# Slot sums of three attention layers on TensorE in two PSUM banks, tile ends after the next tile's logits, packed loop counters

### What does this kernel compute?

```python
# transformer convolution
logits = jnp.einsum('ehd,ehd->eh', q[dst], k[src]) / jnp.sqrt(jnp.float32(D))
seg_max = jax.ops.segment_max(logits, dst, num_segments=n)
expv = jnp.exp(logits - seg_max[dst])
denom = jax.ops.segment_sum(expv, dst, num_segments=n)
attn = expv / denom[dst]
agg = jax.ops.segment_sum(attn[:, :, None] * v[src], dst, num_segments=n)
out = agg.reshape(n, HID) + (x @ Wskip + bskip)
h = jax.nn.gelu(out, approximate=False)
...
# GAT convolution
e = jax.nn.leaky_relu(el[src] + er[dst], 0.2)
m = jax.ops.segment_max(e, dst, num_segments=n)
...
ex = jnp.exp(e - m[dst])
ssum = jax.ops.segment_sum(ex, dst, num_segments=n)
a = ex / ssum[dst]
rst = jax.ops.segment_sum(feat[src] * a[..., None], dst, num_segments=n)
```

### What does the change do?

In the GAT layers too, the sum over the slots is now made on TensorE; the reduction and the tile `red` are gone. `work` has three buffers, and the sums go to two PSUM banks in turn. The add of a chunk's sum to the accumulator stands in the next chunk's `weigh`, behind the multiplication of the rows, and is ordered by a new semaphore `added`; the second chunk of a tile copies instead of adding, so the accumulator needs no memset. `end_tile` stands behind the logits of the next tile's first chunk, and `finish_tile` at place 0 of TensorE before the sums of the first two chunks. The six counters of a tile are packed into two words, which are taken apart by shifts and masks.

The diff, cut to its core:

```diff
-            st.do(v.tensor_copy(kp["sched"][:, PAIRS, 0:T], per[:, 2, :]))
-            st.do(v.tensor_tensor(kp["sched"][:, TAIL, 0:T], per[:, 1, :], per[:, 2, :], ALU.subtract))
+            st.do(v.tensor_copy(kp["sched"][:, COUNT, 0:T], per[:, 0, :]))
...
+            st.do(v.tensor_tensor(cum[:, RECORDS, :], cum[:, RECORDS, :], cum[:, USES, :], ALU.subtract))
+            st.do(v.tensor_copy(kp["sched"][:, TAILS, 1:T + 1], cum[:, RECORDS, :]))
+            st.do(v.scalar_tensor_tensor(kp["sched"][:, CODE, 1:T + 1], cum[:, USES, :], float(1 << TAIL_BITS),
+                                         cum[:, RECORDS, :], ALU.mult, ALU.add))
...
-CHUNKS, RECORDS, USES, PAIRS, TAIL, TAILS = range(6)
+CHUNKS, RECORDS, USES, COUNT, CODE, TAILS = range(6)
+TAIL_BITS = 5
...
-        self.chunks = read(CHUNKS, t, 0, CHUNKS_MAX)
-        self.records = read(RECORDS, t, 0, CHUNKS_MAX // 2)
-        self.before, self.tails = read(USES, t, 0, CHUNKS_MAX // 2), read(TAILS, t, 0, T)
-        self.pairs, self.tail = read(PAIRS, t, 1, E // RUN + 1), read(TAIL, t, 0, 1)
-        self.chunks_end = self.chunks + self.pairs * 2 + self.tail
+        code = read(CODE, t, 0, (CHUNKS_MAX // 2 << TAIL_BITS) + T)
+        count = read(COUNT, t, 2, E // S + 2)
+        self.before, self.pairs = code >> TAIL_BITS, count >> 1
+        self.tails, self.tail = code & ((1 << TAIL_BITS) - 1), count & 1
+        self.records = self.before + self.tails
+        self.chunks = self.before + self.records
+        self.chunks_end = self.chunks + count
...
-        acc, red = sb("acc", [P, F]), sb("red", [P, F])
-        work = sb("work", [P, S, F])
+        acc = sb("acc", [P, F])
+        work = [sb(f"work{b}", [P, S, F]) for b in range(3)]
         dots = sb("dots", [P, S, F]) if layer == "conv" else None
 
-        pe_sums = layer == "conv"
...
-        banks = [ctx.enter_context(nc.psum_tensor(f"{layer}_ps{k}", [P, 512], F32)) for k in range(6)]
-        ps_t, ps_h = (bank[:, 0:F].rearrange("p (k c) -> p k c", k=2) for bank in banks[0:2])
-        ps, ps_sum = banks[2:5], banks[5][:, 0:F]
+        banks = [ctx.enter_context(nc.psum_tensor(f"{layer}_ps{k}", [P, 512], F32)) for k in range(7 if nxt else 2)]
+        ps_sum = [bank[:, 0:F] for bank in banks[0:2]]
+        if nxt:
+            ps_t, ps_h = (bank[:, 0:F].rearrange("p (k c) -> p k c", k=2) for bank in banks[2:4])
+            ps = banks[4:7]
...
                 sp.wait_ge(gathered[b], 16 + u * 16 * S)
+                sp.sem_inc(pace, 1)
                 sp.dma_start(index[b][:], record[:, 0, :].bitcast(I32)).then_inc(index_in[b], 16)
...
+            v.sem_inc(added, 2)
...
-            def add_sums(count):
-
-                v.wait_ge(summed, count)
-                return v.tensor_tensor(acc[:], acc[:], ps_sum, ALU.add)
-
             def weigh(st, w, a, b):
 
-                if pe_sums:
-                    if isinstance(a, int) and a == 0 and b == 0:
-                        st.do(v.memset(acc[:], 0.0))
-                    else:
-                        st.do(add_sums(w.chunk(a, b)))
-                u = w.uses(a, b)
-                v.wait_ge(probs_ready, w.chunk(a, b) + 1)
-                v.tensor_tensor(work[:].rearrange(per_head, h=H),
+
+                c = w.chunk(a, b)
+                first, second = (isinstance(a, int) and b == k for k in range(2))
+                v.wait_ge(probs_ready, c + 1)
+                v.tensor_tensor(work[b][:].rearrange(per_head, h=H),
                                 rows[b][:, :, values:values + F].rearrange(per_head, h=H),
                                 over_dims(prob[:, 0:S, :], D), ALU.mult).then_inc(released[b], 1)
                 st.add(v.tensor_copy(top[:], new_top[:]))
                 st.add(v.tensor_tensor(den[:], den[:], prob[:, S, :], ALU.mult))
                 st.add(v.tensor_reduce(part[:], prob[:, 0:S, :].rearrange("p s h -> p h s"), X, ALU.add))
-                st.add(v.tensor_tensor(acc[:].rearrange(as_heads, h=H), acc[:].rearrange(as_heads, h=H),
-                                       over_dims(prob[:, S, :], D), ALU.mult))
-                if not pe_sums:
-                    v.wait_ge(released[b], u + 2)
-                    st.add(v.tensor_reduce(red[:], work[:].rearrange("p s f -> p f s"), X, ALU.add))
+                if not first:
+                    v.wait_ge(summed, c)
+                    v.wait_ge(added, c + 1)
+                    if second:
+                        v.tensor_copy(acc[:], ps_sum[0]).then_inc(added, 1)
+                    else:
+                        v.tensor_tensor(acc[:], acc[:], ps_sum[0 if b == 1 else 1], ALU.add).then_inc(added, 1)
+                    v.wait_ge(added, c + 2)
+                    st.add(v.tensor_tensor(acc[:].rearrange(as_heads, h=H), acc[:].rearrange(as_heads, h=H),
+                                           over_dims(prob[:, S, :], D), ALU.mult))
                 st.wait()
-                ins = v.tensor_tensor(den[:], den[:], part[:], ALU.add)
-                if not pe_sums:
-                    st.add(ins)
-                    ins = v.tensor_tensor(acc[:], acc[:], red[:], ALU.add)
-                st.do(ins)
-
-            def softmax_sum(st, t):
-
+                st.do(v.tensor_tensor(den[:], den[:], part[:], ALU.add))
+
+            def softmax_sum(st, t, chunks):
+
+                v.wait_ge(summed, chunks)
+                v.wait_ge(added, chunks + 1)
+                v.tensor_tensor(acc[:], acc[:], ps_sum[1], ALU.add).then_inc(added, 1)
                 st.do(v.reciprocal(part[:], den[:]))
                 st.do(v.tensor_scalar(part[:], part[:], kp["has_edges"][:, bass.ds(t, 1)], None, ALU.mult))
+                v.wait_ge(added, chunks + 2)
                 return v.tensor_tensor(out[:].rearrange(as_heads, h=H), acc[:].rearrange(as_heads, h=H),
                                        over_dims(part[:], D), ALU.mult)
 
-            def end_tile(st, w, t):
-
-                if pe_sums:
-                    st.do(add_sums(w.chunks_end))
+            def end_tile(st, t, chunks):
+
                 if layer == "conv":
-                    st.do(softmax_sum(st, t))
+                    st.do(softmax_sum(st, t, chunks))
                     v.tensor_tensor(out[:], out[:], tile_of(kp["b"], t), ALU.add).then_inc(pre_gelu, 1)
                 elif layer == "gat1":
-                    st.do(softmax_sum(st, t))
+                    st.do(softmax_sum(st, t, chunks))
                     st.add(v.tensor_tensor(out[:], out[:], vec["L2_gnn_bias1"][:], ALU.add))
                     v.wait_ge(rows_ready, t + 1)
                     v.tensor_copy(cur[:], tile_of(kp["x"], t)).then_inc(new_x, 1)
...
             def tile(t, first):
-                base = START + PRO + END + (t - 1) * TILE if not first else START
-                hooks = 0 if first else HOOKS
+                base = START + PRO + (t - 1) * TILE if not first else START
                 w = Visit(v, kp, t)
                 st = Steps(v, steps, base + w.chunk(0, 0) * PER)
-                if not pe_sums:
-                    st.add(v.memset(acc[:], 0.0))
-                st.add(v.memset(den[:], 0.0))
                 st.add(v.memset(top[:], LOW))
                 st.add(v.tensor_copy(own[:] if layer == "conv" else own[:, 0:H],
                                      tile_of(kp["a"], t) if layer == "conv" else
                                      kp["er"][:, bass.ds(t, 1), 0:H].rearrange("p a h -> p (a h)")))
                 st.wait()
                 v.sem_inc(begun, 1)
-                assert st.n == PRO, (layer, 1, st.n)
-                for b in range(2):
+                logits(st, w, 0, 0)
+                if not first:
                     n = st.n
-                    logits(st, w, 0, b)
-                    PER_NOW = st.n - n
-                    if b == 1 and not first:
-                        finish_tile(st, t - 1, 1)
-                    n = st.n
-                    weigh(st, w, 0, b)
-                    PER_NOW += st.n - n
-                    assert PER_NOW == PER, (layer, 0, PER_NOW)
-                    if not first:
-                        finish_tile(st, t - 1, 0 if b == 0 else 2)
+                    end_tile(st, t - 1, w.chunks)
+                    v.sem_inc(ended, 1)
+                    assert st.n - n == END, (layer, 2, st.n - n)
+                st.do(v.memset(den[:], 0.0))
+                weigh(st, w, 0, 0)
                 if not first:
-                    assert st.n - PRO - 2 * PER == HOOKS, (layer, 3, st.n - PRO - 2 * PER)
+                    finish_tile(st, t - 1, 0)
+                logits(st, w, 0, 1)
+                if not first:
+                    finish_tile(st, t - 1, 1)
+                weigh(st, w, 0, 1)
+                if not first:
+                    finish_tile(st, t - 1, 2)
+                done = PRO if first else TILE
+                assert st.n == done + 2 * PER, (layer, 3, st.n, done, PER)
 
                 def chunk(w, a, b):
```

(49 more changed lines are left out.)

### Where does the old version spend its time?

The page is one execution under the profiler, slowest core; times in us unless marked ns, Lnnn a source line. Parts: engine busy times, 40 slices in busy tenths (PEclk is TensorE's granted clock), DMA queues, the critical chain, the costliest instruction groups (busy, mean ns, idle before and its releaser), DMA issues. The chain is left out here.

```text
span 9161.6 us, 93226 instructions
## 1 busy us (share of the span) xinstructions
PE 3544.1 (39%) x15280; PEld 2759.6 (30%) x15281; DVE 5672.5 (62%) x11971; ACT 1227.4 (13%) x2744; POOL 5154.9 (56%) x4985
## 2 busy tenths in 40 slices
PE   4008244444447777722222200000055555444454
PEld 3002133333336666611111100000044444444333
DVE  9562477877742222258888767777656666666644
ACT  1002011111111111100000000001112222222211
POOL 0021466665657777767777677777655555544500
PEclk6558566666668888855555555555567677777666
DMA  0211255555423333223333223333222322222200
GB/s 7 73 34 37 61 148 150 144 141 143 131 76 91 89 84 98 85 65 96 93 91 92 68 77 94 88 92 93 68 82 86 96 82 84 86 83 78 74 6 8
DMA packets 485776, 772.78 MB, mean 84 GB/s; under 512 B 296032, under 2 KB 316311, under 8 KB 481980
## 3 DMA queue, kind: packets, MB, share of 16 engines
q0 software_dynamic: 265504, 666.90, 26.3%
q10 hardware_dynamic: 19838, 70.21, 2.1%
q1 hardware_dynamic: 200345, 34.81, 2.0%
HBM read 822.37 MB, written 46.03 MB: 95 GB/s over the span
## 5 line engine op out<-in xcount | busy, mean ns | idle before, releaser
L787 POOL DMA_INDIRECT gat_rows<-scratch_gat,gat_index x1856 | 1858.2, 1001 | 623.8 <-issue 566.3
L1649 POOL DMA_INDIRECT m_rows<-scratch_gat,m_index x928 | 1085.3, 1169 | 905.7 <-DVE m_work L1938 621.8
L787 POOL DMA_INDIRECT conv_rows<-scratch_kv,conv_index x928 | 932.0, 1004 | 561.5 <-DVE conv_work L866 288.0
L1216 POOL DMA_INDIRECT rel_rows<-scratch_x,rel_index x928 | 926.9, 999 | 310.0 <-issue 275.5
L1072 PE MATMUL conv_ps<-conv_work,k_ident 128*128 128x256 f32 x1856 | 689.1, 551 | 996.8 <-DVE conv_work L866 996.8
L1072 PEld LDWEIGHTS conv_ps<-conv_work,k_ident 128*128 128x128 f32 x1856 | 526.3, 291 | 1160.1 <-DVE conv_work L866 1043.8
L876 DVE TENSOR_REDUCE gat_red<-gat_work 128x256 f32<-128x2048 f32 x232 | 832.8, 3590 | 0.0
L557 PE MATMUL gat_ps<-k_ident,gat_cur 128*128 128x128 f32 x100 | 34.4, 448 | 2030.4 <-DVEq L935 1233.6
L1702 PE MATMUL m_ps<-m_work,k_ident 128*128 128x256 f32 x1664 | 544.7, 502 | 377.2 <-DVE m_work L1938 377.2
L557 PEld LDWEIGHTS gat_ps<-k_ident,gat_cur 128*128 128x128 f32 x100 | 14.4, 203 | 2065.8 <-DVEq L935 1252.0
L1448 PE MATMUL rel_ps<-rel_factor,rel_rows 128*128 128x128 f32 x3712 | 554.9, 321 | 174.2 <-DMA rel_rows<-scratch_x,rel_index 174.1
(11 more groups left out here) (449 smaller groups left out, 7844.2 us busy)
## 6 DMA issues: line engine op xcount, KB each, us to landing
m_bc<-scratch_bc ACTq DMA_DIRECT2D x25, 2048.0 KB, 8.2
gat_rows<-scratch_gat,gat_index POOLq DMA_INDIRECT x1856, 2.6
conv_rows<-scratch_kv,conv_index POOLq DMA_INDIRECT x928, 3.1
rel_rows<-scratch_x,rel_index POOLq DMA_INDIRECT x928
m_rows<-scratch_gat,m_index POOLq DMA_INDIRECT x928, 2.6
scratch_runs<-e_runs_sb SPq DMA_DIRECT2D x1, 12890.6 KB
scratch_kv<-p_row ACTq DMA_DIRECT2D x25, 256.0 KB
gat_index<-scratch_slots SPq DMA_DIRECT2D x232, 4.0 KB
```

The costliest lines, as they stand in the source:

```text
L787: pool.indirect_dma_start(out=rows[b][:, s, :], out_offset=None, in_=table, in_offset=bass.IndirectOffsetOnAxis(ap=index[b][:, s:s + 1], a ...
L1216: pool.indirect_dma_start(out=rows[b][:, g, :], out_offset=None, in_=dr["x1"], in_offset=bass.IndirectOffsetOnAxis(ap=index[b][:, g:g + 1] ...
L1649: pool.indirect_dma_start(out=rows[b][:, s, :], out_offset=None, in_=dr["gat3"], in_offset=bass.IndirectOffsetOnAxis(ap=index[b][:, s:s + ...
```

### How long did it take before?

| | |
|---|---|
| Time, median of 3 runs | 9167.94 us |
| Profiled execution, its own time | 9163.31 us |
| Its span in the trace | 9161.6 us |
| Mean granted TensorE clock (share of full speed) | 0.650 |
| Busy: VectorE (DVE) | 5672.5 us, 62% |
| Busy: GpSimd (POOL) | 5154.9 us, 56% |
| Busy: TensorE matmuls (PE) | 3544.1 us, 39% |
| GAT reductions on VectorE (line 876) | 832.8 us, 232 of 3590 ns |
| Gathers of the GAT layers on POOL (line 787) | 1858.2 us busy, 1856 of 1001 ns, 623.8 us idle before them |
| Gathers of conv on POOL (line 787) | 932.0 us busy, 928 of 1004 ns, 561.5 us idle before them |
| Sums on TensorE in conv (line 1072) | 689.1 us busy in 1856 matmuls |

### What did the forecast say?

VectorE was taken to pace the transformer layer and POOL the GAT layers. Gains of 135 us and 45 us, less 6 us for the GAT layers' last sums, made 174 us, so 8994 us, range 8935 to 9085 us.

### What happened to the run time?

The edit saved 3.0% of the run time.

The changed kernel takes 8895.58 us, the median of 8 runs (8892.48 to 8898.29), against 9167.34 us for the kernel before in the same comparison. The ratio is 0.9703, with a 95% interval of 0.9692 to 0.9713.

A forecast was written before the change was run, and what follows sets the result against it.

The forecast's parts named there:

- the 4.4 us at a tile's start: Transformer layer, VectorE's issue gap before a tile's first memset; two counter loads for six should halve it, 2.2 us per tile.
- the two gaps at a tile's end: Transformer layer, VectorE per tile: 4.8 us before the TensorE sum's add, to vanish, and 4.4 us of issue, to halve.
- 0.4 us in each chunk: Transformer layer, VectorE: the add leaves its gap behind the exponential and the scaling waits for it; costs 1.9 us per tile.
- 0.3 us for the memset that goes: Transformer layer, VectorE: the accumulator's memset is gone, a gain of 0.3 us per tile.
- 135 forecast: Transformer layer: net gain 4.8 + 2.2 + 0.3 - 1.9 = 5.4 us per tile, about 135 us over 25 tiles.
- the 53.5 us for which POOL waits: GAT layers: POOL's waiting for VectorE, the most that removing 832.8 us of reductions can give back; 45 us counted.
- 6 us for the last sum on TensorE: End of each GAT layer: the last TensorE sum takes about 3 us longer than the reduction, 6 us in all.
- The way to the other side: Transformer layer waits and semaphores cost VectorE 1.6 us per chunk, TensorE's tile ends cost GAT 60 us: 9230 us; slower 0.06.

### Why was the prediction wrong?

The main cause of the measured gain is the packing of the six counters into two words, not the sums on TensorE. Put alone into the kernel before, it takes 9167.3 us to 8980.8 us, 186 of the 272 us; taken out of the changed kernel, it costs 141 us. In each of five stages, each of 25 tiles begins on VectorE with reading these counters. In the first layer VectorE stood still for 4.43 us there (97.4 us in 22 tiles) and with packed counters for 1.60 us (36.7 us in 23 tiles); 2.83 x 25 = 70.8 us, and that stage became 70.9 us shorter. One load is a sequencer instruction of 303 ns, with register operations of 183 ns around it (medians); there were 750 loads on VectorE and there are 250.

The second cause is the moved end of tile in the first layer. VectorE had waited 4.8 us per tile for the last sum of TensorE; with the end of tile put back there it waits 5.09 us, and the kernel takes 9008.2 us instead of 8895.6, 113 us more.

The forecast was 174 us of gain, the profiled executions differ by 270.6 us. Of the missing 97 us, 66 us lie in stages that the forecast left out, 26 us in the first layer and 5 us in the GAT layers. Point by point:

- *The prediction said that two loads in place of six halve the 4.4 us at a tile's start, and counted that in the first layer only, 55 us.* This is the step that failed. The code that reads the counters is shared by all stages. The relational layer and the fourth layer, which the prediction never named, fell by 27.8 and 37.0 us in the changed kernel, and by 28.4 and 36.9 us with the counters alone; with 1.5 us at the end these are the 66 us. In the first layer the size came out, 4.43 to 2.30 us or 2.13 us per tile, but by two effects that it had not seen: with packed counters alone the gap falls by 2.83 us, and the moved end of tile makes it 0.71 us longer.
- *It took the first layer to be paced by VectorE, with the two gaps at a tile's end as what can be won.* Right. The wait for TensorE (4.8 us per tile) went and the gap at the start shrank by 2.13 us. With the counters alone changed, and with the end of tile alone put back, the stage followed the gaps to within 1 us; with the six counters put back into the changed kernel it rose by 64 us where the gap makes 69.
- *It charged 0.4 us in each chunk for the add that leaves its gap and for the scaling behind it, 1.9 us per tile, less 0.3 us for the memset that goes.* Too much, and this is the 26 us of the first layer (161 us measured, 135 forecast): the two gaps make 4.8 + 2.1 = 6.9 us per tile and the stage gained 161.1 / 25 = 6.4 us, so that all the rest cost 0.5 us and not 1.6. For a chunk in the middle of a tile the charge was about right: from the start of its first product on VectorE to that of the next chunk it took 9.36 us with the old adds and takes 9.78 us with the new ones (medians of 42 chunks each, counters packed and tile end at its old place in both). But the first chunk of a tile now has neither an add nor a scaling and went from 9.23 to 8.81 us: the changed kernel has 87 scalings in 110 chunks, where the kernel before had one in every chunk. In the same pair of kernels the whole first layer differs by 20.3 us, 0.8 us per tile, and 0.5 us of that is a longer wait for TensorE (5.09 against 4.58 us), which the changed kernel does not have.
- *It said that POOL sets the pace of the GAT layers, so that taking 832.8 us of reductions off VectorE gives back no more than the 53.5 us for which POOL waits, and it counted 45, less 6 us for the last sum on TensorE at the end of each layer.* That POOL sets the pace is right; that the total fits (39 us counted, 43.9 us measured) is luck, as the credit went to the wrong part. With the reductions back on VectorE and all else as changed the kernel takes 8896.0 us, against 8895.6: once the counters are packed and the tile ends moved, the new sums are worth nothing. No run shows the 6 us either; with the reductions back the GAT layers take 1.0 us more and not less. The 53.5 us were also not all to be had: they are 58 waits, and 58 gaps of 0.3 us, 17.7 us, stand before these gathers in the changed kernel too, which leaves 36 us. The packed counters alone shorten the GAT layers by 47.0 us (POOL's waiting for VectorE falls to 15.7 us and its gaps of issue from 566.3 to 547.6 us); with six counters, the rest of the change shortens them by 31.3 us (20.6 us and 560.9 us). Either removes nearly all the waiting for VectorE, so the two do not add up. This is most of why the counters are worth 186 us from one side and 141 us from the other. Whether the 31.3 us come from the moved tile ends or from the sums on TensorE was not tried.
- *The way to the other side, dear register waits in each chunk and TensorE holding up the tile ends, had the change lose time.* Little of it showed: the whole of the change except the counters and the first layer's tile end costs 27 us (8980.8 to 9008.2 us), 20 of them in the first layer.

### What carries over to other kernels?

When a helper changes, list its callers before anything is costed: a change said to be about one layer can pay in all. Here 66 us came from stages that were never looked at. In kernels of short tiles with run-time loop counts, look for "issue" gaps at the start of each tile on the engine that sets the pace, and take them as work: each counter loaded there costs its load and its register operations in every tile, and counters that are sums of others or fit into one word need no load of their own. Work taken off an engine that another one paces is worth only the wait that the pacing engine has for it; and once one fix has removed that wait, the second fix earns nothing. Where an operation leaves or enters a loop, count in which iterations it really stands; the first is often another.

### What did the runs show of the hardware that was not expected?

- A loaded counter is dear: 303 ns for the load in the median on VectorE's sequencer, and with its register operations and all else at the tile's start 2.83 / 4 = 0.71 us for each of the four that went in the first layer. The loads, register operations and checks of the reading line sum to 3.4 us per tile on VectorE's sequencer before and to 1.1 us with packed words, over 24 tiles of the first layer; these 2.3 us are less than the 2.83 us by which the gap shrank, and what the rest is was not traced. Nor was it tried which part of the gain belongs to the loads and which to the register operations. In the relational layer TensorE's idle time before the transposes, waiting for ScalarE included, fell from 119.1 us to 54.3 us.
- An `end_tile` placed behind the next tile's logits makes the gap at the tile's start longer, 2.30 us against 1.59 us. The traces show the size and not the reason; that fewer VectorE instructions are queued at that point was not tested.
- The sums of the GAT layers on TensorE, which took its busy time there from 360 to 1496 us of 2620 us, raised its granted clock from 0.51 to 0.73 of full speed, from near its lower level of 1.2 GHz towards the 2.4 GHz level; the stage took the same time at either.
- In the GAT layers of the kernel before VectorE was busy for 2065 of 2665 us and POOL for 1950 us, and yet POOL set the pace, as its gathers follow one another with gaps of mostly 0.3 us (566.3 us in 1785 gaps): for 2516 of the 2665 us it was busy or in such a gap. The Trainium skill, page "Perfetto Trace Analysis", section "Identifying the Most-Contended Engine", has the engine with the highest occupancy optimized first. By that rule it would have been VectorE here, and with packed counters and moved tile ends, taking 827 us of busy time from it (2066.7 to 1240.1 us) moved the kernel by 0.4 us; the measurement decides against the rule in this stage. What told the two apart was whom the waits named: POOL waited 53.5 us for VectorE, and the time freed on VectorE became waiting for gathered rows, 182.1 to 880.2 us.
